# Window attention over the 32 nearest keys: sums and inverses of the weights and the next norm's scaling on GpSimd, query blocks made first, residual one round later

## The diff under test

GpSimd now sums the weights of blocks 0 to 6 by folding halves, adds 1e-8 and takes the power -1; in block 7 VectorE still does it. GpSimd also scales the next norm (`z`), and makes its query blocks ahead of the sums of a block instead of behind its product. On VectorE the residual of block j - 2 moves behind the first round of `select(j)`, and `gather(j - 1)` behind `weights(j)`.

```diff
         infl = asb("infl", [P, 2, GROUPS, KEYS])
         wsel = asb("wsel", [P, 2, GROUPS, KEYS])
         wn = asb("wn", [P, 2, GROUPS, WIDE])
+        fold = asb("fold", [P, GROUPS, KEYS // 2])
+        FOLDS = [(20, 20), (10, 10), (5, 5), (3, 2), (2, 1), (1, 1)]
+        SUM_STEPS = 1 + len(FOLDS) + 1
...
+        def scaled_pool_window(pool, b):
+            pool.wait_ge(ln_rs, 1)
+            for c in range(2):
+                tiles, shape = slice(4 * c, 4 * c + 4), [P, 4, P]
+                xs = x[:, bass.ds(b * T + c * HALF, HALF)].rearrange("p (j f) -> p j f", f=P)
+                pool.tensor_tensor(z[:, tiles, :], xs, mv[:, tiles, 0:1].to_broadcast(shape),
+                                   ALU.subtract).then_inc(A["cen"], 1)
+                pool.wait_ge(A["cen"], c + 1)
+                pool.tensor_tensor(z[:, tiles, :], z[:, tiles, :], rstd[:, tiles, None].to_broadcast(shape),
+                                   ALU.mult).then_inc(ln_z, 4)
+
+        def windows_pool(pool, b, more):
+            def summed(j):
+                pool.wait_ge(A["wsel"], j + 1)
+                pool.tensor_tensor(fold[:, :, 0:40], wsel[:, j % 2, :, 0:40], wsel[:, j % 2, :, 40:80],
+                                   ALU.add).then_inc(A["wsum"], 1)
+                for i, (other_, size) in enumerate(FOLDS):
+                    pool.wait_ge(A["wsum"], SUM_STEPS * j + i + 1)
+                    pool.tensor_tensor(fold[:, :, 0:size], fold[:, :, 0:size], fold[:, :, other_:other_ + size],
+                                       ALU.add).then_inc(A["wsum"], 1)
+                pool.wait_ge(A["wsum"], SUM_STEPS * j + len(FOLDS) + 1)
+                pool.tensor_scalar(wsum[:, j % 2, :, None], fold[:, :, 0:1], 1e-8, None, ALU.add).then_inc(A["wsum"], 1)
+                pool.wait_ge(A["wsum"], SUM_STEPS * (j + 1))
+                pool.tensor_tensor(wrec[:, j % 2], wsum[:, j % 2], minus_one.to_broadcast([P, GROUPS]),
+                                   ALU.pow).then_inc(A["wrec"], 1)
+
             def normalise(j):
-                pool.wait_ge(A["wsum"], 3 * j + 3)
+                if j < NT - 1:
+                    pool.wait_ge(A["wrec"], j + 1)
+                else:
+                    pool.wait_ge(A["lsum"], 3)
...
             for j in range(NT):
+                ahead = j - 1 + FIRST
+                if 1 <= j and ahead < NT:
+                    if j > 1:
+                        pool.wait_ge(A["g"], j - 1)
+                    by_head(pool, qblk, qT, heads, ahead).then_inc(A["qblk"], 1)
+                    by_head(pool, nblk, qn, norm_heads, ahead).then_inc(A["nblk"], 1)
                 if more and j == NT - 2:
+                    scaled_pool_window(pool, b + 1)
                     squares_pool(pool)
+                if j < NT - 1:
+                    summed(j)
                 normalise(j)
-                if j + FIRST < NT:
-                    if j:
-                        pool.wait_ge(A["g"], j)
-                    by_head(pool, qblk, qT, heads, j + FIRST).then_inc(A["qblk"], 1)
-                    by_head(pool, nblk, qn, norm_heads, j + FIRST).then_inc(A["nblk"], 1)
...
                 for k in range(4):
+                    if k == 1 and j >= 2:
+                        residual(j - 2)
                     src = near if k == 0 else work
...
-                dve.wait_ge(A["wsel"], j + 1)
-                dve.tensor_reduce(wsum[:, j % 2], wsel[:, j % 2], AX, ALU.add).then_inc(A["wsum"], 1)
-                dve.wait_ge(A["wsum"], 3 * j + 1)
-                dve.tensor_scalar(wsum[:, j % 2], wsum[:, j % 2], 1e-8, None, ALU.add).then_inc(A["wsum"], 1)
-                dve.wait_ge(A["wsum"], 3 * j + 2)
-                dve.reciprocal(wrec[:, j % 2], wsum[:, j % 2]).then_inc(A["wsum"], 1)
...
+            def last_sums():        # the same three instructions, for block NT - 1, counted on "lsum"
...
             for j in range(NT):
                 if 1 <= j < NT - 1:
                     nearness(j + 1)
-                if j >= 2:
-                    residual(j - 2)
                 select(j)
...
+                weights(j)
+                if j == NT - 1:
+                    last_sums()
                 if j >= 1:
                     gather(j - 1)
-                weights(j)
...
                 if more and j == NT - 3:
-                    for c in range(2):
-                        norm_scaled(dve, b + 1, c)
+                    dve.wait_ge(ln_sd, 1)
+                    dve.reciprocal(rstd[:, :], std[:, :]).then_inc(ln_rs, 1)
```

More of the change, by code:

```diff
@@ L217, in norm_tensor @@
                     ins.then_inc(ln_t, 1)
-        eps_tiles = sb("eps", [P, 5])
-        ln_eps, rms_eps, dist_eps, one, minus_half = (eps_tiles[:, i:i + 1] for i in range(5))
+        eps_tiles = sb("eps", [P, 6])
+        ln_eps, rms_eps, dist_eps, one, minus_half, minus_one = (eps_tiles[:, i:i + 1] for i in range(6))
         actx = ExitStack()
@@ L292, in program @@
             hebb hebbc qp q qq vp v vt vtok vd vw sum sig h1p h1 modp mod spl m mqq nrm kT kn qn hebp nsq norm gated gateT
-            hebd qblk nblk d2p near dist max rep infl wsel wsum wn wTp wT ctx g out res
+            hebd qblk nblk d2p near dist max rep infl wsel wsum wrec lsum cen wn wTp wT ctx g out res
         """.split()}
@@ L495, in blocks_pool @@
                 by_head(pool, nblk, qn, norm_heads, j)
-        def windows_pool(pool, more):
+        def scaled_pool_window(pool, b):
[22 more added lines that the diff above has]
+                                   ALU.pow).then_inc(A["wrec"], 1)
             def normalise(j):
-                pool.wait_ge(A["wsum"], 3 * j + 3)
+                if j < NT - 1:
+                    pool.wait_ge(A["wrec"], j + 1)
+                else:
+                    pool.wait_ge(A["lsum"], 3)
                 if j >= 2:
@@ L663, in weights @@
                                          ALU.mult).then_inc(A["wsel"], 1)
-                dve.wait_ge(A["wsel"], j + 1)
-                dve.tensor_reduce(wsum[:, j % 2], wsel[:, j % 2], AX, ALU.add).then_inc(A["wsum"], 1)
-                dve.wait_ge(A["wsum"], 3 * j + 1)
-                dve.tensor_scalar(wsum[:, j % 2], wsum[:, j % 2], 1e-8, None, ALU.add).then_inc(A["wsum"], 1)
-                dve.wait_ge(A["wsum"], 3 * j + 2)
-                dve.reciprocal(wrec[:, j % 2], wsum[:, j % 2]).then_inc(A["wsum"], 1)
+            def last_sums():
+                j = NT - 1
+                dve.wait_ge(A["wsel"], NT)
+                dve.tensor_reduce(wsum[:, j % 2], wsel[:, j % 2], AX, ALU.add).then_inc(A["lsum"], 1)
+                dve.wait_ge(A["lsum"], 1)
+                dve.tensor_scalar(wsum[:, j % 2], wsum[:, j % 2], 1e-8, None, ALU.add).then_inc(A["lsum"], 1)
+                dve.wait_ge(A["lsum"], 2)
+                dve.reciprocal(wrec[:, j % 2], wsum[:, j % 2]).then_inc(A["lsum"], 1)
             def gather(j):
@@ L1862, in _ @@
             pool.wait_ge(filled, len(pads))
-            for i, e in enumerate((LN_EPS, RMS_EPS, 1e-8, 1.0, -0.5)):
+            for i, e in enumerate((LN_EPS, RMS_EPS, 1e-8, 1.0, -0.5, -1.0)):
                 pool.memset(eps_tiles[:, i:i + 1], e)
@@ L1869, in _ @@
             with pool.Fori(0, B - 1) as b:
-                windows_pool(pool, True)
+                windows_pool(pool, b, True)
                 end_section(pool, "pool", b + (NSEC_A + 1))
-            windows_pool(pool, False)
+            windows_pool(pool, B - 1, False)
             end_section(pool, "pool", NSEC_A + B)
```

## The computation

```python
def _L0_attn_a_ref(x, ...):                   # x is the layer-normed input
    query_sparse = relu(einsum('btd,nde->btne', x, enc_q))     # 8 heads of 16
    value_sparse = relu(einsum('btd,nde->btne', x, enc_v))
    metric = _dynamic_metric(query_sparse.reshape(Bb, Tt, NH * HD), ...)
    for h in range(NH):
        k_windows = q_h[:, idx, :]            # the token itself and the 63 before it
        diff = k_windows - q_h[:, :, None, :]
        dist = sqrt((diff * diff * m_h).sum(axis=-1) + 1e-08)
        dist = where(mask[None], dist, inf)
        neg_d, loc = top_k(-dist, K)          # K = 32
        infl = exp(-topd)
        infl = infl / (infl.sum(axis=-1, keepdims=True) + 1e-08)
        context = einsum('btk,btkd->btd', infl, neighbor_v)
        ...                                   # a gated term with a 16x16 matrix per head
        outs.append(q_h * context)
    return stack(outs, axis=2).reshape(Bb, Tt, NH * HD) @ decoder

x = x + _L0_attn_a_ref(_layernorm(x), ...)
x = x + _L0_ffn_ref(_layernorm(x), ...)
x = x + _L0_attn_b_ref(_layernorm(x), ...)
x = x + _L0_ffn_ref(_layernorm(x), ...)
```

## Baseline

| what | value |
|---|---|
| time, median of 3 runs | 3908.29 us (3905.14 to 3919.33) |
| profiled execution | 3917.19 us, span 3914.7 us |
| granted TensorE clock, mean of the span | 0.913 |
| window attention, 70 to 780 us: VectorE busy | 595.96 of 710 us |
| the same: TensorE, ScalarE, GpSimd busy | 442.57, 202.67, 166.34 us |
| the same: granted TensorE clock | 0.77 |
| one block, 284 to 301 us: VectorE busy | 15.31 of 17 us |
| `wsum` + 1e-8 and `wrec`, mean of one (L667, L669) | 171 and 202 ns |
| GpSimd's product `wn`, one (L502) | 1.25 us |
| GpSimd's query block `qblk` or `nblk`, one (L479) | 1.92 us |

### Profiler output for the unedited kernel

How to read it: one execution, slowest core, us unless ns; L and a number is a source line. 1 busy time by engine, 2 the same in 40 slices (tenths; PEclk the granted TensorE clock), 3 DMA queues, 4 the chain that set the end, 5 groups by cost and what they waited for, 6 DMA issues and landing times.

```text
span 3914.7 us, 66992 instructions
## 1 busy us (share of the span) xinstructions
PE 3219.3 (82%) x23946; PEld 1833.1 (47%) x23946; DVE 2872.0 (73%) x8331; ACT 1914.7 (49%) x3607; POOL 835.7 (21%) x673
## 2 busy tenths in 40 slices
PE   4676766479798898987998989999579898898987
PEld 4565656222225234255676767767222225234255
DVE  4978888689884876824887878877688894876823
ACT  2332332168684775853333333333168684774852
POOL 2222222110110100000554545545110110200000
PEclk7877787689999999998999999999689999999998
DMA  2010110200000010000000000000200000010000
GB/s 62 1 33 0 33 31 3 63 18 16 6 30 8 5 32 1 2 1 30 5 1 2 1 1 1 1 1 1 63 18 17 5 30 8 5 33 1 2 1 22
DMA packets 65613, 58.04 MB, mean 15 GB/s; under 512 B 15040, under 2 KB 49152, under 8 KB 65280
## 3 DMA queue, kind: packets, MB, share of 16 engines
q1 hardware_dynamic: 65280, 53.78, 5.1%
HBM read 41.03 MB, written 12.19 MB: 14 GB/s over the span
## 4 chain that ended last, share of the span: by engine, by line
PE 58%; DVE 26%; ACT 6%; issue 5%; SPq 2%; DMA 2%; POOL 0%; PEldq 0%; DVEq 0%; another core or an unknown queue 0%; ACTq 0%; PEld 0%; POOLq 0%
DVE mpart L1191 11%; PE ps L1258 9%; PE ps L1661 6%; PE ps L1375 6%; PE ps L1633 6%; PE ps L1386 5%; PE ps L1246 5%; PE ps L1176 5%; DVE work L652 4%; PE ps L1647 3%; DVE best L649 3%; PE ps L1548 3%; ACT probs L1360 2%; PE ps L561 2%; PE ps L1552 1%
## 5 line engine op out<-in xcount | busy, mean ns | idle before, releaser
L1191 DVE TENSOR_REDUCE mpart<-ps 128x1 f32<-128x512 f32 x2048 | 1256.8, 680 | 189.9 <-PE ps L1176 177.1
L1360 ACT ACTIVATE probs<-ps 128x512 f32<-128x512 f32 x2048 | 1112.6, 597 | 439.3 <-PE ps L1246 394.1
L1258 PE MATMUL ps<-probs,v_aug 128*32 128x256 f32 x8192 | 668.1, 399 | 21.0 <-ACT attT L1352 11.6
L1176 PE MATMUL ps<-k_op,q_op 62*128 62x512 bf16 x2048 | 423.5, 410 | 166.8 <-DVE mpart L1191 129.7
L1246 PE MATMUL ps<-q_op,k_op 64*128 64x512 bf16 x2048 | 411.1, 398 | 87.2 <-SPq L150 41.0
L1686 ACT ACTIVATE c_p<-ps,c_shift 128x128 f32<-128x128 f32 (+7 forms) x256 | 189.7, 741 | 563.3 <-DVE c_shift L1722 563.2
L1424 DVE SCALAR_TENSOR_TENSOR src<-ps,wt,src 128x128 f32<-128x128 f32 x512 | 144.2, 344 | 420.0 <-PE ps L1386 420.0
L1246 PEld LDWEIGHTS ps<-q_op,k_op 64*128 64x128 bf16 x2048 | 99.0, 93 | 532.5 <-ACT probs L1360 402.6
L1777 POOL TENSOR_TENSOR c_p<-c_p,c_rec 128x128 f32<-128x128 f32 (+7 forms) x256 | 293.3, 1146 | 236.7 <-DVE c_rec L1729 236.0
L1661 PEld LDWEIGHTS ps<-c_pT,c_v 128*128 128x128 f32 x2304 | 286.3, 192 | 55.5 <-issue 55.5
L1258 PEld LDWEIGHTS ps<-probs,v_aug 128*32 128x32 f32 x8192 | 164.5, 109 | 314.5 <-issue 228.6
(11 more groups left out here) (243 smaller groups left out, 4517.1 us busy)
## 6 DMA issues: line engine op xcount, KB each, us to landing
q_op<-q_dram SPq DMA_DIRECT2D x384, 32.0 KB
v_win<-v_dram SPq DMA_DIRECT2D x32, 320.0 KB, 7.2
q_dram<-q_part SPq DMA_DIRECT2D x24, 256.0 KB, 2.1
k_op<-k_dram SPq DMA_DIRECT2D x64, 48.0 KB
v_dram<-v_tok SPq DMA_DIRECT2D x4, 512.0 KB, 3.4
f_w<-in_L_ffn_w SPq DMA_DIRECT2D x2, 1024.0 KB
k_op<-k_dram SPq DMA_DIRECT2D x64, 32.0 KB
q_op<-sh SPq DMA_DIRECT2D x128, 4.0 KB, 1.8
```

The source lines that it names most:

```text
L1176: pe.matmul(PS[:, MAX_AT + (i + r) % MAX_BANKS, :], q_op[rows, 2 * u + p, qt * P:(qt + 1) * P], k_op[rows, u, half * HALF:(half + 1) * HAL ...
L1191: dve.tensor_reduce(mpart[:, col:col + 1], PS[:, MAX_AT + (i + r) % MAX_BANKS, :], AX, ALU.max).then_inc(F["mxd"], 1)
L1258: ins = pe.matmul(PS[32 * h:32 * h + 32, 6, cols], v_aug[:, kt, u, :], probs[:, g % 2, h, cols], start=(kt == 0 and part == 0), stop=(kt = ...
L1360: act.activation(probs[:, g % 2, h, :], PS[:, i % SCORE_BANKS, :], ACT.Exp, scale=scale).then_inc(F["p"], 1)
```

## Expected

VectorE was taken to set the pace in the window attention; about 11 us per looped batch, 33 us for three, and about 11 in the last gave 43 us off 3908: 3865 us, between 3845 and 3886.

## Timing with the edit

The kernel needs nearly the same time, 0.37% less.

The changed kernel takes 3900.04 us (median of 20 runs, 3889.57 to 3909.33) against 3916.37 us for the kernel before in 20 runs (3902.42 to 3921.36). The ratio is 0.9963, with a 95% interval of 0.9954 to 0.9972: about 14 us faster by the ratio (16 us by the medians), a third of the 43 us that were forecast, and outside the forecast's range of 3845 to 3886. The profiled execution has a span of 3891.0 us, against 3914.7.

A forecast was written before the change was run, and what follows sets the result against it.

The forecast's parts named there:

- GpSimd's chain of sums: On GpSimd: first fold 0.65 us, six small ones some 1.5, then 0.3 and the power 1.66, about 4.3 us.
- VectorE sets the pace in this stage: In the window attention, a block takes about 17 us, nearly all of it VectorE's own work.
- the four moves: Work taken off VectorE in window attention: sums, next norm's scaling, residual's waits, and gather order; about 43 us together.
- the sums': VectorE's sums, addition and reciprocal: about 1.25 us a block; 5 x 1.25 per looped batch, 6.2 in the last.
- The other 18 us of the forecast: Non-sums terms: looped batches, residuals 2.1 + 0.9 + 0.9 + 0.9 and norm 3.1 - 3.3; last batch, 2.1 + 4.5 less 2.
- the slack: TensorE's spare time at the decoder: GpSimd's product was to end near the decoder's end, about 1.5 us inside it.
- The rival named beforehand: GpSimd's small folds about 1 us each, weights 3.6 us late in five blocks of four batches, 72 us: 3937 us; slower 0.05.
- Moving the residual: VectorE's residual waits for the decoder, 16.6 and 14.0 us in all, shrink when moved one round (2.8 us) later.
- The scaling of the norm on GpSimd: Saves VectorE 3.1 us a batch in three batches, but VectorE waits some 3.3 us for later queries, eating the gain.
- the sums' gain of blocks 0 and 1: Said to be lost, because VectorE then waits longer for the distances of block 3 (4.39 us before).
- The loss of 2 us at the last batch's tail: In the last batch, 2 us taken off its 2.1 + 4.5 + 6.2, leaving about 11 us.

## Review

### Why the prediction was wrong

The main cause of the small gain is GpSimd's chain of sums, folds and power. A batch is worked in eight blocks, 0 to 7; in block 2 of the second batch the chain ends after the decoder, TensorE stands idle for 1.27 us (2.34 us in block 4), its clock stays at half, and the distances for the block three further on take 8.2 us instead of 4.3. VectorE then waits 4 to 6 us for them, twice a batch: 38.4 us of new waits in all. With the six small folds left out (the kernel then leaves the weights unnormalised), 2.2 us less on GpSimd per block, those waits are gone and the kernel takes 3867.1 us instead of 3900.0.

Step by step:

- That VectorE sets the pace in this stage, and that the four moves take work off it, was right: its busy time fell by 41.6 us.
- The term of the forecast that came to nothing is the sums': 25 of the 43 us (five blocks of 1.25 us in three batches, 6.2 us in the last). With the sums put back on VectorE and the rest of the change kept, the kernel took 3899.8 us, the same ratio to the kernel before as with them on GpSimd (0.9963). The other 18 us of the forecast came to about 14.
- GpSimd's chain of sums was estimated at 4.3 us ahead of the 1.25 us product (the parts named come to 4.1). It measured 5.3 us: the first fold 0.86 instead of 0.65, the six small ones 2.17 instead of 1.5, the addition 0.25, the power 1.67, with gaps of 0.08 between them. A fold of 16 elements takes 0.22 us and one of 8 still 0.21, so most of a small fold's time does not depend on its size. "GPSIMD Engine Reference" of the Trainium skill, in "Elementwise — side-by-side cycle accounting", has 4497 ns for an addition of 2048 elements; by that rate alone, as an estimate, the 312 elements of the six folds would be 0.69 us. The trace does not agree for such small sizes: they took 2.17 us.
- The step that failed is the slack: the chain was said to end near the decoder's end, about 1.5 us inside what TensorE has to spare. It ended 1.2 us after the decoder's end, and the room was not there: TensorE has it only while the distances take 4.3 us, which they do only at the full clock. In the same block of the kernel before, TensorE starts on the decoder at half clock (0.50) after its idle time, runs decoder and transposes without a gap, and is at 1.00 from the context on. With a gap of 1.27 us ahead of the transposes it stayed at 0.50 to the end of the distances. A late product did not only shift TensorE's work by its lateness; it doubled the time of what followed. The kernel before already showed the slow case: in block 0 of the second batch, after 7.77 us of idle time, context and distances ran at 0.50, the distances took 8.2 us, and VectorE waited 4.39 us for them. With the same late product and extra transposes of an identity put into the gap, the block that took 8.2 us for its distances took 4.3 and VectorE's wait of 5.19 us was gone. In other blocks of that kernel a gap of 2.33 us remained and the clock still fell; it took 3887.9 us, a ratio to the kernel before of 0.9941 (0.9924 to 0.9958), which overlaps the changed kernel's 0.9954 to 0.9972.
- Whether a chain of the estimated length would have fitted stays open, as no run had it; the short one took 4.3 us with the product. By subtraction, as an estimate, 5.55 us instead of 6.53 would leave a gap of about 0.3 us in block 2 of that batch and 1.4 us in block 4, and the latter is more than the 1.27 us that kept the clock at half.
- "TensorE: Matmul & The Clock Gate" of the Trainium skill, Part 1, says that the default state is throttled and that activity releases it. The trace agrees as to the two levels, 0.50 after the idle time and 1.00 later in the kernel before, but not every stretch of work released it: in the changed kernel context and distances ran 11.8 us without a gap at 0.50.
- The rival named beforehand, small folds of 1 us each making the product late, had the right mechanism of lateness but the wrong size and the wrong path: the folds took 0.21 to 0.52 us, and a gap of 1.3 us was enough, by way of the clock. Its 3.6 us past the slack do not follow from its own numbers: folds of 1 us instead of 1.5 us together add 4.5 us, 3.0 past a slack of 1.5.
- Moving the residual, the addition of the result to x, one round later was right in size: its waits fell from 30.6 to 13.2 us, by 17.4, where the sum has 21 less 2 at the tail.
- The scaling of the norm on GpSimd was to cost VectorE 3.3 us of waiting for the queries per batch. It waited 1.1 us in the changed kernel, in which VectorE itself came late, and 1.9 to 2.1 us with the six folds left out.
- In the first batch, the sums' gain of blocks 0 and 1 was lost at block 3 as forecast: the wait there grew from 3.84 to 6.61 us. In the other batches it did not grow but fell, from 4.39 to 2.72 us in the second. With the six folds left out it grew in all four, to 6.3 to 6.8 us.
- The loss of 2 us at the last batch's tail came as forecast: the residual of block 6 there waits 4.30 us instead of 2.27.
- The forecast started from 3908 us, the median of three runs; over 20 runs the kernel before takes 3916.4, so 43 us off would be 3873, within the range. The starting point is not what failed.

As the chain stands, moving the sums was worth nothing within the intervals, and the 14 us that were gained are the worth of the other moves; with the chain 2.2 us shorter, the kernel is 33 us below the one with the sums on VectorE (3867.1 against 3899.8). That the gather behind the weights is not what delays TensorE was shown by putting it back ahead of them: 3897.8 us, with 90.2 us of waits for distances.

### What to carry to other kernels

Slack of an engine whose clock depends on what it did before is not a number: read the time of its next stages at the clock that they will have once a gap stands in front of them. A trace of the kernel before may already hold a round that ran at the lower clock, as it did here, and its durations are the ones to count with. Work given to a slower engine should be checked as a chain of waits, with every small instruction at its full cost, against the first engine that needs its result, and not only against the engine that is relieved.

### What the runs showed of the hardware that was not expected

TensorE stayed at half clock through 11.8 us of unbroken work: in the changed kernel context and distances ran from 281.85 to 293.6 us without a gap at 0.50, while in the kernel before, one block of the same batch was at the full clock after 5.9 us of decoder and transposes. The kernel before has such a stretch too, context and distances from 254.97 to 266.7 us:

```profile
255.00:258.40 3.40, 3.40 (x16) 3.40 (x17) 3.40 (x31) 0.00 (x0) 0.00 (x0) 0.50 0.00 0
258.40:266.80 8.40, 8.40 (x43) 8.33 (x43) 3.91 (x13) 0.00 (x0) 4.37 (x3) 0.50 0.00 0
```

Why the one kind of stretch raised the clock and the other did not was not tried.

In block 0 of the second batch the change made the same stage faster. In the kernel before, after 7.8 us of idle time ahead of the context, the distances of block 3 ran at 0.50 and took 8.2 us (above); in the changed kernel they ran at 0.90 to 1.00 and took 4.5:

```profile
254.30:256.30 2.00, 2.00 (x19) 2.00 (x18) 1.87 (x2) 0.00 (x0) 1.11 (x2) 0.90 0.00 0
256.30:258.90 2.60, 2.60 (x27) 2.60 (x27) 0.01 (x1) 0.00 (x0) 2.04 (x8) 1.00 0.00 0
```

That is the shorter wait at block 3, 2.72 us instead of 4.39. The product came late here (the transposes started at 246.3 us, 2.54 us of idle time ahead of the context), but the lateness does not explain it: with extra transposes in the later blocks the product of block 0 came as late against the context (2.73 us of idle time), and the distances took 8.2 us and the wait 6.68; with the sums back on VectorE the idle time was 8.08 us, and the distances took 4.5 us and the wait 1.14. What decides it stays open.
